# A graph layer ahead of an expert layer: first columns as strips, sums kept in PSUM, three last columns row by row

### What does this kernel compute?

```python
def _L0_gnn_ref(x, adj, w):            # x 4096x256, adj 4096x4096, w 256x256, all float32
    A = adj + jnp.eye(adj.shape[0], dtype=adj.dtype)
    deg = jnp.sum(A, axis=1)
    d_inv_sqrt = jax.lax.rsqrt(deg)
    A_hat = A * d_inv_sqrt[:, None] * d_inv_sqrt[None, :]
    mm_1 = A_hat @ x
    return jax.nn.elu(mm_1 @ w)
...
x = x + _L0_gnn_ref(_layernorm(x, axis=-1), adj, L0_gnn_w)
x = x + _L0_ffn_ref(_layernorm(x, axis=-1)[None], ...)[0]   # top 2 of 8 experts, 256 -> 512 -> 256
```

### What was edited?

- Columns 0 and 1 for rows 0 to 3 are worked as eight strips of 128 matrix columns by 2048 rows. A strip needs the degrees of one tile of 128 rows, two halves; its products go to all eight PSUM banks.
- Products of several columns are summed in PSUM, for four row blocks at a time: columns 0 and 1, then column 2, then columns 3 and 4. `acc` gets 8 copies and 16 additions before the row part.
- For rows 6 and 7 the degree's share of columns 0 to 4 is not read again. VectorE folds the four 128-parts of their transposed blocks (ten folds), and TensorE sums the fold over partitions. Of the rows' own reading 1536 columns are left (8 pieces of 0.75 MiB).
- The row part has three columns (24 products). `times_w` of the row before comes after the second product.
- x comes in blocks of four tiles instead of eight.
- The last row goes through the tail in two halves, and the low parts of the early expert weights are made by VectorE instead of GpSimd, with the high parts spread between the last steps of ScalarE.

```diff
-LAST = (NB - 2, NB - 1)
-LEAD = NB * (NB - len(LAST))
+XR = 3
+LAST = (NB - 3, NB - 2, NB - 1)
+NL = len(LAST)
+LEAD = NB * (NB - NL)
+HALF = NB // 2
+FOLDS = (NB - 2, NB - 1)
+STRIPS = 2 * SUB
...
+    strips = [(j, a) for j in range(2) for a in range(SUB)]
+    pairs = [(j, i) for j in (0, 1) for i in range(HALF, NB)]
+    pairs += [(2, i) for i in range(NB)]
+    pairs += [(j, i) for j in (3, 4) for i in range(HALF)]
+    pairs += [(3, i) for i in range(HALF, NB)] + [(4, i) for i in (6, 7, 4, 5)]
+    pairs += [(j, i) for i in range(NB) for j in LAST]
+    units = [(tile, cols) for tile in range(NT)
+             for cols in ([(0, N // 2), (N // 2, N)] if tile < FOLDS[0] * SUB else [(LAST[0] * BW, N)])]
+    items, done, z_after = [], {}, {}
     n_deg = 0
     def degree_unit(n_prod):
-        t, u = units[n_deg]
-        items.append(Item(len(items), DEG, n_deg, n_prod, t=t, unit=u))
-        if u == 2 * SUB - 1:
-            z_after[t] = n_prod - 1
-    for _ in range(2 * SUB):
-        degree_unit(0)
-        n_deg += 1
-    ahead = len(units) - n_deg
-    for n_prod, (j, i) in enumerate(pairs):
+        tile, cols = units[n_deg]
+        items.append(Item(len(items), DEG, n_deg, n_prod, tile=tile, cols=cols))
+        if cols[1] == N:
+            done[tile] = n_deg + 1
+    for n_prod, (j, a) in enumerate(strips):
+        for _ in range(2):
+            degree_unit(n_prod)
+            n_deg += 1
+        items.append(Item(len(items), PROD, n_deg, n_prod, j=j, a=a))
...
+    goals = [(STRIPS - 1, n_deg), (13, n_deg + 8), (20, n_deg + 16), (25, n_deg + 24), (35, len(units))]
...
+PIECES = [Piece(i, i, 0, SUB) for i in range(NB - 1)] + [Piece(NB - 1, NB - 1, 0, 2), Piece(NB, NB - 1, 2, SUB)]
...
+    chain_due = {z_after[t]: t for t in range(2, FOLDS[0])} | {LEAD - 1 + k: t for k, t in enumerate(FOLDS)}
+    z_due = {n + 1: t for n, t in chain_due.items()}
+    fold_due = LEAD - 2
+    load_x_due = {0: 1, 3: 2, 8: 3, 10: 4, 18: 5, 25: 6, 30: 7}
+    prepare_due = {2: 1, 6: 2, 11: 3, 13: 4, 21: 5, 28: 6, 33: 7}
+    def added_before(b):
+        if b.j == 2:
+            return None if b.i < HALF else added[at[2, b.i - HALF]]
+        if b.j == 3:
+            return added[at[2, b.i + HALF]] if b.i < HALF else added[at[4, b.i - HALF]]
+        return added[at[4, HALF + b.i]]
...
+    fold, fold_new = folded[:, 0:NF], folded[:, NF]
...
-    ps_prod = ps("ps_prod", [P, 2, KC, BW])
-    ps_out = ps("ps_out", [P, SUB, C])
-    ps_turn = ps("ps_turn", [P, BW])
-    ps_gate = ps("ps_gate", [P, NT, E])
+    ps_all = ctx.enter_context(nc.psum_tensor("ps_all", [P, 4, KC, BW], F32))
+    ps_out = ps_all[:, 2].rearrange("p k i -> p (k i)").rearrange("p (t c) -> p t c", c=C)
+    ps_turn = ps_all[:, 3, 0]
+    ps_degree = [ps_all[:, 3, f, NT * E:NT * E + SUB] for f in range(NF)]
+    ps_gate = ps_all[:, 3, 1, 0:NT * E].rearrange("p (t e) -> p t e", e=E)
...
+            elif b.strip:
+                sp.dma_start(raw[:, b.slot, :, :], adj[b.j, 0:HALF, :, b.a, :].rearrange("i p f -> p i f")
                              ).then_inc(raw_loaded[b.slot], 16)
...
-        for n in range(EARLY):
-            weights.low_part(pool, n, early[n])
+                add_rows(PIECES[b.i - 2])
+        for p in PIECES[NB - 2:]:
+            add_rows(p)
...
+        m_high_part(first)
+        m_high_part(second)
         turned_rows(NB - 3, 1)
-        normalise_rows(NB - 2)
-        elu_parts(NB - 1)
+        relu_part(first)
+        exp_part(first)
+        relu_part(second)
+        exp_part(second)
+        normalise_rows(PIECES[NB - 2])
+        high_parts(1)
         turned_rows(NB - 2, 0)
+        high_parts(1)
         turned_rows(NB - 2, 1)
-        for n in range(EARLY):
-            weights.high_part(act, n, early[n])
-        normalise_rows(NB - 1)
+        normalise_rows(first)
+        high_parts(1)
         turned_rows(NB - 1, 0)
+        normalise_rows(second)
+        high_parts(2)
         turned_rows(NB - 1, 1)
+        high_parts(EARLY - 5)
...
+            if t in FOLDS:
+                dve.wait_ge(fold_summed, FOLDS.index(t) + 1)
+                other = ps_degree[FOLDS.index(t)]
+            else:
+                other = sum_a[:, tiles, 1]
...
+        def fold_block(b):
+            f = FOLDS.index(b.i)
+            block_t = raw[:, b.slot, :, :].rearrange("p a i -> p i a")
+            if b.j == 0:
+                dve.tensor_reduce(fold[:, f, :], block_t, AX.X, ALU.add).then_inc(fold_made, 1)
+            else:
+                dve.tensor_reduce(fold_new, block_t, AX.X, ALU.add).then_inc(fold_made, 1)
+                dve.wait_ge(fold_made, fold_count[b.n_prod])
+                dve.tensor_tensor(fold[:, f, :], fold[:, f, :], fold_new, ALU.add).then_inc(fold_added, 1)
+                dve.wait_ge(fold_added, fold_count[b.n_prod] - NF)
...
+        first, second = PIECES[NB - 1:]
+        whole_sum(first)
+        whole_sum(second)
+        m_low_part(first)
+        m_low_part(second)
+        x2(PIECES[NB - 2])
+        x2(first)
+        x2(second)
+        for n in range(EARLY):
+            weights.low_part(dve, n, early[n])
...
+        def strip(b):
+            pe.wait_ge(z_low, b.n_prod + 1)
+            pe.wait_ge(a_high, b.n_prod + 1)
+            zh, zl = z_parts[:, b.j, 0, b.a, :], z_parts[:, b.j, 1, b.a, :]
+            hi, lo = a_hi[b.n_prod % HB], a_lo[b.n_prod % HB]
+            final = b.n_prod == STRIPS - 1
+            def times(i, c, z, part, stop=False):
+                return pe.matmul(ps_all[:, i, c, :], z[:, c * P:(c + 1) * P], part[:, i, :],
+                                 start=b.n_prod == 0 and z is zh and part is hi, stop=stop, skip_group_check=True)
+            if final:
+                pe.wait_ge(a_low, b.n_prod + 1)
+                for i in range(HALF):
+                    for c in range(KC):
+                        times(i, c, zh, hi)
+                        times(i, c, zl, hi)
+                        last = times(i, c, zh, lo, stop=True)
+                    last.then_inc(strip_done, 1)
+                pe.wait_ge(strip_done, HALF).then_inc(block_done, 1)
+                return
+            for c in range(KC):
+                for z in (zh, zl):
+                    for i in range(HALF):
+                        times(i, c, z, hi)
+            pe.wait_ge(a_low, b.n_prod + 1)
+            for c in range(KC):
+                for i in range(HALF):
+                    last = times(i, c, zh, lo)
+            last.then_inc(block_done, 1)
...
+        def fold_sums(t):
+            f = FOLDS.index(t)
+            pe.wait_ge(acc_added, added[at[4, NB - 1]])
+            pe.wait_ge(fold_added, len(folds) - 2 * NF + f + 1)
+            for k in range(SUB):
+                last = pe.matmul(ps_degree[f][:, k:k + 1], fold[:, f, k * P:(k + 1) * P], one, start=True, stop=True,
+                                 skip_group_check=True)
+            last.then_inc(fold_summed, 1)
...
+            one_, two_, three_ = row_blocks[i]
+            product(one_)
             if i >= 3:
                 row_logits(i - 3, 1)
-            product(second)
+            product(two_)
+            if i:
+                times_w(PIECES[i - 1])
             if i >= 2:
                 turn_rows(i - 2, 0)
-        turn_rows(NB - 3, 1)
-        row_logits(NB - 3, 0)
-        times_w(NB - 1)
+            product(three_)
+            if i >= 2:
+                row_logits(i - 2, 0)
+                turn_rows(i - 2, 1)
+        times_w(PIECES[NB - 1])
         row_logits(NB - 3, 1)
+        times_w(PIECES[NB])
...
```

More of the change, by code:

```diff
@@ L22 @@
 NB = N // BW
-NPAIR = NB // 2
-PT = 2 * SUB
 YT = 2
@@ L52, with __init__ @@
 class Item:
-    def __init__(self, n, kind, n_deg, n_prod, t=0, unit=0, j=0, i=0):
+    def __init__(self, n, kind, n_deg, n_prod, tile=0, cols=None, j=0, i=0, a=None):
         self.n, self.kind, self.n_deg, self.n_prod = n, kind, n_deg, n_prod
         self.slot, self.load = n % RING, n // RING + 1
[L58 to L64, removed]
@@ L67, in plan @@
-def plan():
-    pairs = [(j, i) for j in range(LAST[0]) for i in range(NB)] + [(j, i) for i in range(NB) for j in LAST]
-    units = [(t, u) for t in range(NB) for u in range(2 * SUB)]
-    items, z_after = [], {}
+        self.tile, self.cols = tile, cols
+        self.j, self.i, self.a = j, i, a
+        self.strip = a is not None
+        self.row = n_prod - LEAD if n_prod >= LEAD else None
+        self.diagonal = kind == PROD and (self.strip or j == i)
+        self.folded = kind == PROD and n_prod < LEAD and not self.strip and i in FOLDS
@@ new lines, in __init__ @@
+        self.first = j in (LAST[0] if n_prod >= LEAD else 0, 2, 3)
+        self.last = j in (LAST[-1],) if n_prod >= LEAD else j in (1, 2, 4)
+def plan():
+    strips = [(j, a) for j in range(2) for a in range(SUB)]
[7 more added lines that the diff above has]
+    items, done, z_after = [], {}, {}
@@ new lines, in plan @@
+    for n_prod, (j, i) in enumerate(pairs, STRIPS):
```

(193 more changed lines are left out.)

261 lines of the change are left out of this document (118 added, 143 removed).

### What did one profiled run look like?

One profiled execution on the slowest core, in us unless ns is written; L12 is line 12 of the kernel. 1 busy time (PEld: TensorE's weight loads), 2 busy tenths in 40 slices (PEclk: granted clock), 3 DMA queues, 4 the chain that ended last, 5 costly groups with the idle time before them and its releaser, 6 DMA issues. The chain is left out here.

```text
span 900.9 us, 12197 instructions
## 1 busy us (share of the span) xinstructions
PE 696.7 (77%) x3692; PEld 588.0 (65%) x3693; DVE 547.5 (61%) x958; ACT 432.0 (48%) x553; POOL 222.9 (25%) x229
## 2 busy tenths in 40 slices
PE   0499799989989999788788232299999999999800
PEld 0377578868867887777678121188888888888700
DVE  2445677786768675555563859655555555555546
ACT  5787778777767644444455433122222222222223
POOL 2000200050011001111121810135555555455300
PEclk9999999999999999889888555589999999999955
DMA  9999899999999953333325132322222222222169
GB/s 369 394 422 397 356 395 417 411 412 415 410 384 344 401 234 117 141 138 142 116 72 183 52 128 81 134 71 74 74 66 76 70 70 70 70 66 74 54 225 340
DMA packets 58472, 190.62 MB, mean 212 GB/s; under 512 B 6144, under 2 KB 35072, under 8 KB 41792
## 3 DMA queue, kind: packets, MB, share of 16 engines
q1 hardware_dynamic: 47264, 167.30, 47.4%
q0 software_dynamic: 6816, 18.62, 6.5%
q10 hardware_dynamic: 4352, 4.20, 1.3%
HBM read 172.40 MB, written 17.69 MB: 211 GB/s over the span
## 5 line engine op out<-in xcount | busy, mean ns | idle before, releaser
L593 PE MATMUL ps_prod<-w1l,w1r 128*128 128x512 f32 x344 | 139.9, 407 | 50.1 <-ACT w1l L334 36.0
L492 DVE TENSOR_TENSOR w1l<-raw,w1l 128x2048 fp32r<-128x2048 f32 x43 | 99.1, 2304 | 77.9 <-ACT w1l L334 77.8
L324 ACT ACTIVATE raw<-raw 128x2048 f32<-128x2048 f32 x64 | 122.3, 1912 | 34.5 <-DMA raw<-adj_rows_in 34.5
L595 PE MATMUL ps_prod<-w1l,w1r 128*128 128x512 f32 x344 | 138.2, 402 | 0.0
L593 PEld LDWEIGHTS ps_prod<-w1l,w1r 128*128 128x128 f32 x344 | 67.1, 195 | 67.2 <-issue 53.1
L334 ACT ACTIVATE w1l<-raw 128x2048 fp32r<-128x2048 f32 x43 | 82.1, 1910 | 50.2 <-POOL raw L289 19.9
L1059 ACT ACTIVATE hr<-ps_ht 128x512 fp32r<-128x512 f32 x71 | 42.6, 600 | 117.5 <-PE ps_ht L1146 117.5
L1032 POOL DMA_INDIRECT parts<-yo,dst x71 | 70.1, 988 | 115.6 <-DVE yo L1089 112.5
L1138 PE MATMUL ps_o<-w2r,hr 128*128 x284 | 85.6, 301 | 3.7 <-issue 2.1
L1024 POOL DMA_INDIRECT xg<-rows,ids x71 | 69.1, 973 | 70.8 <-POOLq L1234 48.1
L599 PE MATMUL ps_prod<-w1l,w1r 128*128 128x512 f32 x344 | 85.0, 389 | 0.0
(11 more groups left out here) (135 smaller groups left out, 1455.6 us busy)
## 6 DMA issues: line engine op xcount, KB each, us to landing
raw<-adj_rows_in SPq DMA_DIRECT2D x64, 1024.0 KB, 9.6
raw<-adj_in SPq DMA_DIRECT2D x64, 1024.0 KB, 9.1
y<-parts SPq DMA_DIRECT2D x32, 256.0 KB, 8.9
xs<-x_in SPq DMA_DIRECT2D x4, 1024.0 KB, 10.7
xs<-x_in SPq DMA_DIRECT2D x8, 512.0 KB, 3.9
rows<-xh SPq DMA_DIRECT2D x8, 512.0 KB, 5.3
raw<-w_in SPq DMA_DIRECT2D x8, 512.0 KB, 8.4
b1a<-w_in SPq DMA_DIRECT2D x8, 512.0 KB, 3.6
```

Source lines behind the costliest of these rows:

```text
L324: act.activation(whole, whole, ACT.Copy, accum_out=sum_a[:, b.tile, b.half:b.half + 1]).then_inc(summed_a, 1)
L492: dve.tensor_tensor(a_lo[b.n_prod % HB], raw[:, b.slot, :, :], a_hi[b.n_prod % HB].bitcast(F32), ALU.subtract).then_inc(a_low, 1)
L593: pe.matmul(out, zh[:, a, at], hi[:, a, :], start=b.first and a == 0, stop=False, skip_group_check=True)
L595: pe.matmul(out, zl[:, a, at], hi[:, a, :], start=False, stop=False, skip_group_check=True)
```

### How fast was the old version?

| what | value |
|---|---|
| median of 3 runs | 904.45 us (903.56 to 906.61) |
| profiled execution, time of its own | 902.67 us |
| its span in the profile | 900.9 us |
| TensorE busy | 696.7 us (77%) |
| VectorE busy | 547.5 us (61%) |
| ScalarE busy | 432.0 us (48%) |
| GpSimd busy | 222.9 us (25%) |
| HBM read | 172.40 MB |

### Did it help?

Change in run time: -3.9%.

| | before | after |
|---|---|---|
| median | 904.0 us (902.57 to 906.61, 4 runs) | 869.76 us (868.02 to 870.13, 4 runs) |
| ratio | | 0.9614 (95%: 0.9588 to 0.9640) |
| span of the profiled execution | 900.9 us | 867.8 us |
| HBM read | 172.40 MB | 161.91 MB |
| end of the column part (product 47 before, 39 after) | 327.9 us | 303.8 us |

The kernel became 34 us faster. By the three marks in the table, the column part gained 24.1 us, the row part lost 8.2 us (156.1 before, 164.3 after, with eight products more), and the tail (from the last product to the logits) gained 17.7 us (46.1 before, 28.4 after). From the logits to the end both take the same, 371 us.

The account below looks back on a forecast made before the run. The prediction took the first part as bound by transfers, the second by a chain before the product with w. Gains 55 - 12 + 13 = 56 us gave 848 us; 8 us for stalls made it 856, between 840 and 878.

Parts of the forecast that it names:

- the row part: Second part, row by row: eight products more cost 43 us, less the vanished wait and low clock; net 12 us lost.
- ten folds: VectorE in the first part: ten folds of about 2.9 us come, 24 additions of 1.22 us go; called even.
- the tail: From last product to logits: 46 us before, estimated 33 us without overlap with GpSimd's low parts; a gain of 13.
- the column part: First part, bound by transfers: about 122 MB becomes about 98 MB, end moves from 325 to 270 us, gain 55 us.
- the likeliest case: Whole kernel: 856 us, that is 848 us plus 8 us for stalls; chance of faster 0.94.
- the low clock: Row part, matmuls behind the wait: 385 ns against 283 at full clock, some 4 us, should vanish.
- the last five products: End of the first part: transfers done at 250 us, the next five products bring TensorE to 270 us.
- bound by transfers nearly throughout: First part: DMA moves 413 GB/s at a share of 1.01, so its end was estimated from bytes at about 400 GB/s.
- The earlier start of TensorE: First part: TensorE waits 36.0 us for its first block; starting earlier is inside the 55 us gain.
- The wait: Row part: TensorE's wait for the sum's low part before times_w, 26.6 us, should vanish with times_w behind two products.
- 8 us for stalls at the seams: Between the parts: 8 us taken off the gain for the last two z tiles and reuse of PSUM.
- The slower side: Strips take some 12 us instead of 8, TensorE waits for copies and folds; ends near 912 us; chance slower 0.04.

### Why was the prediction right, and where it was off?

The time fell inside the range, 13.8 us above the likeliest case (869.8 against 856): 34 us were gained where 48 were forecast.

The main cause of the outcome. Up to the logits the change gained in two places and lost little in a third. In the row part, a chain (sum, high part, low part, then the product with w) had made TensorE wait 24.5 us and run its next matmuls at the low clock (0.90 granted over the row part, 1.00 after the change). Behind two products instead of one, and with a third product in each row, the chain is hidden. So eight more products, 8 x 5.44 = 43.5 us of matmuls, lengthened the row part by only 8.2 us (156.1 to 164.3), while the column part, largely bound by transfers, became shorter by 24.1 us. Moving the product with w back to after the first product cost 12.9 us. The three columns alone, put into the kernel before, took it from 906.3 to 896.6 us: the row part was then 164.4 us long, and the column part ended at 315.4 us, 12.5 us earlier than before. The other 11.6 us of the column part came neither from the folds (without them it ended at 304.3 us, with 10 MiB more read) nor from the strips (without them at 304.3 us); sums kept in PSUM, in place of 24 additions to `acc`, are the likely source, argued from TensorE's waits for a PSUM buffer (43.0 us with the three columns alone, 2.4 us in the changed kernel) and not run apart.

In the tail, 17.7 us were gained up to the logits. Eight small VectorE operations that had taken 18.1 us beside GpSimd's low parts of the expert weights went back to 0.16 us each, but for one of 1.22 us. Which part of the change did this was only in part taken apart: with these low parts given back to GpSimd in the new order, three operations were slow and the last matmul for the logits came 4.3 us later, so the rest must come from the new order and from halving the last row, which were not run apart. The 9.4 us which that run cost lie for the most part behind the logits, where GpSimd's last low parts held the next stage.

Luck had a share in how near the forecast came. The column part and its seams together were forecast to gain 55 - 8 = 47 us and gained 24.1; the row part came out 3.8 us and the tail 4.7 us better than forecast, 8.5 us together, which covered over a third of what was missing.

- The column part: forecast to end at 270 us after 325 before, a gain of 55 us. The end before was right (327.9), the end after was 303.8: a gain of 24. This is the step that was furthest off, and two terms in it were mis-sized. A fold (VectorE adds the four parts of a block, so that the degrees of rows 6 and 7 need not be read again) was put at 2.9 us, for which the prediction named no row, and ten folds called even with 24 additions less. A fold took 3.94 us plus 0.69 us for the addition that eight of them need, 44.8 us in all. With the folds made by contiguous additions, 26.5 us in all, 18.3 us of VectorE less, the column part ended at 290.4 us and the kernel took 855.0 us, 14.8 us less. And the last five products were given 20 us after their data, less than the 5 x 5.3 = 26.5 us that the forecast's own rate makes; 42.9 us passed, from 260.9 to 303.8 us: the four last folds make products come 6.9 us apart, TensorE waits from 290.7 to 293.1 us for an addition before it can sum the folds, and the product behind that gap starts at the low clock (0.50 granted from 295.6 to 300.9 us).
- That the column part was bound by transfers nearly throughout: too simple. With the folds left out, 10 MiB more were read and the time was 867.9 us, the same. The transfers of the changed kernel ran at a share of 0.83 from 90 to 135 us and 0.47 from 260 us on, and a buffer comes free only after its fold. Without folds the shares in the same windows were 0.97 and 0.72, which fits; but that run had also more to transfer, so that the one causes the other is in part argued.
- The earlier start of TensorE was held to lie inside the transfer bound. Right: without strips it started at 33.9 instead of 16.5 us, and the kernel took 870.8 us.
- The row part: a loss of 12 us forecast, 8.2 measured. The wait vanished as said: in the changed kernel TensorE does not wait once for the low part between 303.8 and 468.0 us. The low clock cost more than the 4 us forecast. At it a matmul of the product with w takes 0.41 us and starts 0.213 us after the last, at the full clock 0.28 and 0.118. The 168 of the row part before took 60.7 us in sum, against 47.0 after; 13.7 / 0.13 makes about 105 slow ones, and 105 x 0.095 us makes 10 us. With the wait of 24.5 that is 34.5 us, about the 35.3 by which 43.5 us of new products exceed the 8.2 us of longer row part.
- The tail: 33 us forecast, 28.4 measured, a gain of 17.7 instead of 13. The mechanism, small operations of VectorE held by GpSimd's, was right: with the low parts on GpSimd again three operations of 2.2 us returned. But there GpSimd's own last low parts cost more than they did, the next stage waiting for them until 506.6 us.
- 8 us for stalls at the seams between the parts: the allowance was in place but of the wrong size. The last five products ahead of the row part took 42.9 us, some 16 us over five at 5.44 us.
- The slower side, strips at 12 us each, did not come about: the eight strips' blocks are copied from 13.6 to 76.7 us, 9.0 us apart. The other half of it, TensorE waiting for copies out of PSUM and for folds, did in part: such waits are small by themselves (2.4 us for an addition), but the folds did eat a gain, as told above.

### What carries over to other kernels?

When one part is bound by transfers and another by a short chain, work moved from the first into the second can be nearly free until the chain is covered (here 43.5 us of matmuls lengthened it by 8.2 us); count how many products stand between a chain's start and its use. Before saving bytes by computing, price the added operation by its access pattern on the engine that does it and see that engine's idle time where it lands: here ten folds, 44.8 us of VectorE, ate all that 10 MiB less had saved, and contiguous additions brought 14.8 us back. An early start was worth nothing here, where the same bytes have to arrive by the same product: TensorE started 17.4 us earlier and the column part ended within 0.5 us of the same time. When work goes to another engine, look at both sides: what it no longer holds up, and what now waits for it.

### What did the runs show of the hardware?

A VectorE reduction of 128x2048 float32 to 128x512, over four elements 2 KiB apart, took 3.92 to 3.95 us, where an addition of two contiguous 128x2048 operands took 2.29. The Trainium skill, "VectorE: DVE Perf Modes", section "The perf-mode tier table", lists `tensor_reduce` in the 1x mode, as it does `tensor_tensor` in float32 with 2293 ns for 2048 elements. The second figure agrees with this trace (2.29 us). By the same mode the reduction would take about as long, an estimate from that page; the measurement says 1.7 times that for this view. In the routing stage, VectorE's reductions (maximum and minimum) of 128x256 to 128x32, over eight neighbouring elements, took 0.42 us, as long as its two-input operations of 128x256 there; this points to the spacing of the elements and not to the reduction, but no run changed the one without the other.

Small VectorE operations with two inputs in SBUF took 2.2 us instead of 0.16 beside GpSimd's making of low parts, each about as long as one of GpSimd's operations (2.3 us). Beside a GpSimd addition of 1.26 us in the changed kernel, one such operation took 1.22 us. The Trainium skill, "SBUF — State Buffer", section "Who interferes with whom", says that a VectorE instruction with two SBUF inputs contends with a GpSimd instruction that reads SBUF; the trace agrees.

After a gap of TensorE from 290.7 to 295.6 us, broken only by 16 matmuls of one column, matmuls of 512 columns started 0.43 us apart for 5.3 us, at a granted clock of 0.50, that is 1.2 GHz, and then 0.227 us apart, at 2.4 GHz.

Shorter waits lowered the clock too, and not at once. With the product with w moved back to after the first product, TensorE went on at the full clock after waits of 2.59 and 2.15 us, with matmuls of 256 columns 0.118 us apart, and fell to the low clock, 0.213 us apart, 0.6 to 0.8 us later. After waits of 1.27 to 1.41 us it stayed at the full clock. In the kernel before, after waits of 4.07 to 6.05 us, the first matmuls were already at the low clock.
